# Block attention and mixture of experts: PSUM banks dealt to all products, the down product in eight pieces, products that nobody reads, and another order

**Profiler page.** One profiled execution on the slowest core, in us unless ns is written; L12 is line 12 of the kernel. 1 busy time (PEld: TensorE's weight loads), 2 busy tenths in 40 slices (PEclk: granted clock), 3 DMA queues, 4 the chain that ended last, 5 costly groups with the idle time before them and its releaser, 6 DMA issues. The chain is left out here.

```text
span 478.0 us, 10033 instructions
## 1 busy us (share of the span) xinstructions
PE 418.3 (88%) x3616; PEld 389.3 (81%) x3616; DVE 320.6 (67%) x872; ACT 183.8 (38%) x409; POOL 166.9 (35%) x274
## 2 busy tenths in 40 slices
PE   0566559979599999998999998999899999997876
...
PEclk9965567999889999998799999999999999999897
...
GB/s 177 156 179 160 147 194 52 94 101 74 134 70 57 36 132 29 51 95 126 13 12 57 58 145 21 55 34 131 61 23 1 57 0 24 23 2 1 23 0 23
DMA packets 30380, 33.81 MB, mean 71 GB/s; under 512 B 2596, under 2 KB 25124, under 8 KB 30140
## 3 DMA queue, kind: packets, MB, share of 16 engines
...
## 5 line engine op out<-in xcount | busy, mean ns | idle before, releaser
L792 PE MATMUL PO<-VB,PT 128*128 128x68 f32 x768 | 96.6, 277 | 0.7 <-DVE oblk L605 0.7
L792 PEld LDWEIGHTS PO<-VB,PT 128*128 128x128 f32 x768 | 91.9, 194 | 2.3 <-issue 2.1
L528 POOL TENSOR_TENSOR hid<-gsil,ups 128x256 f32<-128x256 f32 x64 | 47.1, 737 | 108.0 <-DVE ups L684 107.0
L594 DVE TENSOR_REDUCE nmax<-SA 128x12 f32<-128x384 f32 x128 | 65.2, 550 | 26.8 <-PE SA L756 26.4
L700 PE MATMUL X<-x_h,wgu_h 128*128 128x256 f32 x256 | 77.2, 302 | 1.8 <-DVE ups L684 1.7
L426 ACT ACTIVATE PT<-SB 128x384 f32<-128x384 f32 x128 | 56.1, 489 | 55.7 <-PE PO L792 28.1
L700 PE MATMUL X<-x_l,wgu_h 128*128 128x256 f32 x256 | 73.0, 285 | 0.0
L700 PE MATMUL X<-x_h,wgu_l 128*128 128x256 f32 x256 | 72.8, 285 | 0.0
L753 PE MATMUL SA<-KS,QS 96*128 96x256 bf16 x128 | 39.5, 309 | 21.5 <-DMA KS<-parts_d 14.3
L605 DVE TENSOR_TENSOR oblk<-PO,linv 128x192 f32<-128x192 f32 x128 | 54.6, 505 | 2.2
L534 POOL TENSOR_TENSOR hid_l<-hid,hid_h 128x256 fp32r<-128x256 f32 x64 | 46.5, 736 | 22.4 <-ACT hid_h L458 22.2
...
## 6 DMA issues: line engine op xcount, KB each, us to landing
...
```

Source lines behind the costliest of these rows:

```text
L528: nc.gpsimd.tensor_tensor(hid[k % 2][:, :], gsil[k % 2][:, :], ups[k % 2][:, :], ALU.mult)\
L594: nc.vector.tensor_reduce(nmax[:, 0:NC_, h], SA[h % 2][:, 0:SC] .rearrange("p (c s) -> p c s", s=BS), AX.X, ALU.max, negate=True)\
L792: last = pe.matmul(o[:, dst:dst + PW], PT[k % 2][:, n, src:src + P], v[:, t, 2 * k + n, :], start=True, stop=True)
```

**Old kernel.**

- median of three runs: 478.05 us
- the profiled execution's own time: 479.83 us
- its span in the profile: 478.0 us
- mean granted TensorE clock: 0.925
- TensorE products: 418.3 us busy (88%), 3616
- VectorE: 320.6 us busy (67%)
- ScalarE: 183.8 us busy (38%)
- GpSimd: 166.9 us busy (35%)

**Reference program.**

```python
x = x + attn(layernorm(x))
x = x + ffn(layernorm(x))

# attn: 16 heads of 16, 8 blocks of 32 keys
scores = einsum('bhsd,bhjkd->bhsjk', q, kb) * 0.25      # masked above the diagonal
w = softmax(scores)                                      # over the 32 keys of a block
w = w * include                                          # blocks up to the query's own
out = einsum('bhsjk,bhjkd->bhsd', w, vb)
return (out / (norm + 1e-06)) @ Wo.T

# ffn: 8 experts, the best 2 of each token
probs = softmax(x @ router_gate.T); topk_scores, ids = top_k(probs, 2)    # scores then sum to 1
gate, up = (x @ gate_up[e])[..., 0::2], (x @ gate_up[e])[..., 1::2]
out += score_e * ((up * silu(gate)) @ down[e])
```

**Patch.** Four things are changed together.

1. The eight banks belong to no stage. A table (BANKS) names the bank of each unit of PE_ORDER, and of each head of A and B, and a unit waits until the bank's last user has been read.
2. The down product is eight units, one for each expert, of six matmuls each (both halves of the tokens). They add into one bank, which a product of one row of zeros by 512 columns clears first. A piece waits for its own expert's hidden rows alone, and the hidden rows of the next image wait for the piece that reads theirs.
3. Ahead of 11 units TensorE issues products of a bfloat16 identity with 384 columns of a table, into the bank that the unit then writes: 158 in all. Nobody reads them.
4. All five lists are in another order. The gate products and down pieces of image 0 also wait only for the weights of their own expert, not for all.

The bank table, the other lists and the renaming of banks in the code that reads them are left out here.

```diff
 PE_ORDER = """
...
-    PV7.6 sb6.2 gu6.0-1 PV7.7 sb6.3 gu6.2-3 oT7 gu6.4 wo7 gu6.5-7 x2T7 rt7 lt7 dn6.0-1 sT7 sb7.0-2 gu7.0-1 sb7.3
-    gu7.2-7 dn7.0-1
+    B7.7 PV7.6 dn5.2 sT6 dn5.3 PV7.7 dn5.4 sb6.0 gu6.0-1 oT7 dn5.5-7 sb6.1 gu6.2-3 wo7 sb6.2 gu6.4-5 sb6.3
+    gu6.6-7 x2T7 dn6.0-1 rt7 dn6.2 lt7 dn6.3-7 sT7 sb7.0 gu7.0-1 sb7.1 gu7.2-3 sb7.2 gu7.4-5 dn7.0-1 sb7.3
+    gu7.6-7 dn7.2-7
 """
...
+UNREAD = """
+    xT0.0*41 q0.0*8 xT1.0*23 q1.0*8 xT2.0*26 q2.0*8 mT0.0*24 xT3.0*7 rt7.0*1 sT7.0*9 sb7.0*3
+"""
...
-PER = {"A": 8, "B": 8, "PV": 8, "dn": 2, "gu": 8, "sb": 4}
+PER = {"gu": 8, "sb": 4}
...
-def shared_banks():
-
-    order = [u for u in units(PE_ORDER) if u[0] in SHARED]
-    bank = {u: n % 2 for n, u in enumerate(order)}
-    before = {u: order[n - 2] for n, u in enumerate(order) if n >= 2}
+def deal():
+
+    digits = iter(int(c) for c in BANKS if not c.isspace())
+    bank, before, last = {}, {}, {}
+    for stage, b, k in units(PE_ORDER):
+        if stage == "dn" and k:
+            bank[stage, b, k] = bank[stage, b, 0]
+            continue
+        for n in (2 * k, 2 * k + 1) if stage in ("A", "B") else (k,):
+            user = bank[stage, b, n] = next(digits)
+            if user in last:
+                before[stage, b, n] = last[user]
+            last[user] = stage, b, n
     return bank, before
...
-        SA = [pb(f"SA{n}") for n in range(2)]
-        SB = [pb(f"SB{n}") for n in range(2)]
-        PO = [pb(f"PO{n}") for n in range(2)]
-        X = [pb(f"X{n}") for n in range(2)]
+        banks = [pb(f"bank{n}") for n in range(8)]
...
                 if stage == "hs":
                     act.wait_ge(hid_done, at(b, NE, k + 1))
-                    wait(act, ready["dn"], at(b, TT))
+                    wait(act, ready["dn"], at(b, NE, k + 1 - NE))
...
                 if stage == "dx":
-                    bank = x_bank("dn", b, k)
-                    dve.wait_ge(ready["dn"], at(b, TT, k + 1))
+                    bank = bank_of("dn", b)
+                    dve.wait_ge(ready["dn"], at(b, NE, NE))
...
+            def wait_until_free(stage, b, k):
+
+                if (stage, b, k) not in BEFORE:
+                    return
+                s, b, k = BEFORE[stage, b, k]
+                if s == "A":
+                    pe.wait_ge(a_max, at(b, NH, k + 1))
+                elif s == "B":
+                    pe.wait_ge(exp_done, at(b, NH, k + 1))
+                elif s == "PV":
+                    pe.wait_ge(pv_drained, at(b, 8, k + 1))
+                elif s in ("q", "k"):
+                    pe.wait_ge(rest_done, at(b, 2, 1 if s == "q" else 2))
+                elif s == "wo":
+                    pe.wait_ge(x1_done, at(b, TT, TT))
+                elif s == "dn":
+                    pe.wait_ge(drained["dn"], at(b, TT, TT))
+                else:
+                    pe.wait_ge(drained[s], at(b, PER.get(s, 1), k + 1))
+
+            def unread_products(stage, b, k):
+
+                for n in range(N_UNREAD.get((stage, b, k), 0)):
+                    pe.matmul(bank_of(stage, b, k)[:, 0:3 * P], ident_b, tables_b[:, :, :].rearrange("p a n -> p (a n)"),
+                              start=True, stop=True)
...
                     for h in (2 * k, 2 * k + 1):
-                        if h >= 2 or b > 0:
-                            pe.wait_ge(a_max, at(b, NH, h - 1))
-                        bank = SA[h % 2]
+                        wait_until_free("A", b, h)
+                        bank = bank_of("A", b, h)
...
                 if stage == "gu":
-                    if b == 0 and k == 0:
-                        pe.wait_ge(lo_split, N_GU)
+                    if b == 0:
+                        pe.wait_ge(lo_split, N_WO + k + 1)
...
                 if stage == "dn":
+                    if b == 0 and k == 0:
+                        pe.wait_ge(sel_loaded, 16)
                     if b == 0:
-                        pe.wait_ge(lo_split, N_DN)
-                    pe.wait_ge(hid_lo, at(b, NE, NE))
-                    last = three_products(bank[:, 0:H], lambda a, e: (hid_h, hid_l)[a][:, e, P * k:P * (k + 1)],
-                                          lambda a, e: (wdn_h, wdn_l)[a][:, e, :], range(NE), True, True)
+                        pe.wait_ge(lo_split, N_GU + k // 2 + 1)
+                    if k == 0:
+
+                        pe.matmul(bank[:, :], sel[0:1, 1, :], sel[0:1, 2:6, :].rearrange("r e n -> r (e n)"),
+                                  start=True, stop=False)
+                    pe.wait_ge(hid_lo, at(b, NE, k + 1))
+                    for t in range(TT):
+                        last = three_products(bank[:, H * t:H * (t + 1)],
+                                              lambda a, e: (hid_h, hid_l)[a][:, e, P * t:P * (t + 1)],
+                                              lambda a, e: (wdn_h, wdn_l)[a][:, e, :], (k,), False,
+                                              k == NE - 1 and t == TT - 1)
                     last.then_inc(ready["dn"], 1)
```

More of the change, by code:

```diff
@@ L65 @@
 SP_ORDER = """
[L66 to L69, removed]
+    xres0 w0.0 xload1 w0.1-2 qP0 w0.3 kP0 w0.4 xload2 w0.5 stack0 qP1 w0.6 kP1 w0.7 xload3 stack1 w0.8 mS0
@@ L70 @@
+    xload4 w0.9 qP2 kP2 w0.10-11 mS1 w0.12 stack2 xload5 xres1 qP3 kP3 mS2 stack3 qP4 xres2 kP4 mS3 stack4
+    xload6 dx0.1 dx0.0 xload7 qP5 xres3 kP5 mS4 stack5 dx1.1 dx1.0 qP6 xres4 kP6 mS5 stack6 dx2.1 dx2.0 qP7
+    xres5 kP7 mS6 stack7 dx3.1 dx3.0 xres6 mS7 dx4.1 dx4.0 xres7 dx5.1 dx5.0 dx6.0-1 dx7.0-1
 """
 ACT_ORDER = """
-    w0.0-1 xS0 w0.2 qS0 kS0 w0.3 vS0 w0.4 xS1 w0.5 qS1 kS1 w0.6 vS1 w0.7 xS2 w0.8 qS2 kS2 w0.9-10 mS0 w0.11-14
-    ex0.0-2 mS1 ex0.3-7 ex1.0 vS2 xS3 ex1.1 oS0 qS3 ex1.2 kS3 ex1.3-7 x2S0 vS3 mS2 oS1 xS4 lS0 qS4 top0 kS4
@@ L74 @@
[L74 to L78, removed]
@@ L84 @@
-    th5.5 ex7.2 hs5.5 th5.6 ex7.3 th5.7 x2S6 hs5.6-7 ex7.4 lS6 ex7.5 top6 ex7.6 sS6 ex7.7 bS6.0-2 th6.0-1 hs6.0
-    bS6.3 hs6.1 th6.2-3 oS7 hs6.2-3 th6.4 hs6.4 th6.5-6 hs6.5 th6.7 x2S7 hs6.6-7 lS7 top7 sS7 bS7.0-2 th7.0-1
-    bS7.3 hs7.0-1 th7.2-3 hs7.2 th7.4 hs7.3 th7.5 hs7.4 th7.6 hs7.5 th7.7 hs7.6-7
+    w0.0-1 xS0 w0.2 qS0 kS0 w0.3 vS0 w0.4 xS1 w0.5 qS1 kS1 w0.6 vS1 w0.7 xS2 w0.8 qS2 kS2 w0.9 mS0 w0.10-11
+    ex0.0-2 mS1 ex0.3 w0.12-13 ex0.4-7 w0.14 xS3 ex1.0-1 oS0 vS2 qS3 kS3 ex1.2 x2S0 ex1.3 lS0 ex1.4-5 top0 mS2
@@ new lines @@
+    ex1.6-7 sS0 xS4 bS0.0 vS3 th0.0-1 qS4 bS0.1 hs0.0 th0.2 hs0.1 th0.3 ex2.0 bS0.2 th0.4 hs0.2 th0.5 oS1
+    hs0.3-5 kS4 ex2.1 bS0.3 th0.6-7 x2S1 ex2.2 hs0.6-7 ex2.3-5 lS1 ex2.6 mS3 ex2.7 top1 sS1 vS4 bS1.0 th1.0-1
+    oS2 xS5 hs1.0-1 qS5 bS1.1 th1.2-3 hs1.2-3 ex3.0 bS1.2 th1.4-5 hs1.4 kS5 ex3.1 hs1.5 bS1.3 th1.6-7 x2S2 ex3.2
+    hs1.6-7 ex3.3-5 lS2 ex3.6 mS4 ex3.7 top2 xS6 sS2 vS5 bS2.0 th2.0-1 oS3 hs2.0-1 qS6 bS2.1 th2.2-3 hs2.2-3
+    ex4.0 bS2.2 th2.4-5 hs2.4-5 kS6 ex4.1 bS2.3 th2.6-7 x2S3 ex4.2 hs2.6-7 ex4.3-5 lS3 ex4.6 mS5 ex4.7 top3 xS7
@@ new lines @@
+    sS3 vS6 th3.0 bS3.0 th3.1 oS4 hs3.0-1 qS7 bS3.1 th3.2-3 hs3.2-3 ex5.0 bS3.2 th3.4-5 hs3.4-5 kS7 ex5.1 bS3.3
+    th3.6-7 x2S4 ex5.2 hs3.6-7 ex5.3-5 lS4 ex5.6 mS6 ex5.7 top4 sS4 bS4.0 th4.0-1 oS5 hs4.0-1 bS4.1 th4.2-3
+    hs4.2-3 ex6.0 bS4.2 th4.4-5 hs4.4 ex6.1 hs4.5 bS4.3 th4.6-7 x2S5 ex6.2 hs4.6-7 ex6.3-4 lS5 ex6.5 mS7 ex6.6
+    top5 ex6.7 sS5 bS5.0 th5.0-1 oS6 hs5.0-1 vS7 bS5.1 th5.2-3 hs5.2 ex7.0 hs5.3 th5.4 bS5.2 th5.5 ex7.1 hs5.4
+    bS5.3 hs5.5 th5.6-7 x2S6 ex7.2 hs5.6-7 ex7.3-4 lS6 ex7.5-6 top6 ex7.7 sS6 bS6.0 th6.0-1 oS7 hs6.0-1 bS6.1
@@ L87 @@
+    th6.2-3 hs6.2 bS6.2 hs6.3 th6.4-5 bS6.3 hs6.4 th6.6 hs6.5 th6.7 x2S7 hs6.6 lS7 hs6.7 top7 sS7 bS7.0 th7.0-1
+    hs7.0 bS7.1 th7.2 hs7.1 th7.3 hs7.2 bS7.2 th7.4 hs7.3 th7.5 hs7.4 bS7.3 hs7.5 th7.6-7 hs7.6-7
 """
 POOL_ORDER = """
-    z0.0-1 ln0 qP0 kP0 ln1 qP1 kP1 ln2 qP2 kP2 ln3 ms0 ln4 ms1 qP3 ln5 kP3 res0 ms2 qP4 top0 kP4 res1 ln6 hp0.0
-    hl0.0 hp0.1 hl0.1 hp0.2 ms3 hl0.2 hp0.3 hl0.3 hp0.4 hl0.4 hp0.5 hl0.5 hp0.6 hl0.6 hp0.7 hl0.7 qP5 top1 hp1.0
-    hl1.0 kP5 ln7 hp1.1 hl1.1 hp1.2 hl1.2 res2 hp1.3 hl1.3 hp1.4-5 hl1.4 ms4 hl1.5 hp1.6-7 hl1.6-7 top2 hp2.0
@@ L92 @@
[L92 to L96, removed]
+    z0.0-1 ln0 qP0 kP0 ln1 qP1 kP1 ln2 ms0 ln3 qP2 kP2 ms1 ln4 res0 qP3 kP3 ms2 top0 ln5 hp0.0-1 hl0.0-1 qP4
@@ new lines @@
+    hp0.2-3 hl0.2 hp0.4 hl0.3 hp0.5 hl0.4-5 res1 kP4 hp0.6-7 hl0.6-7 ms3 top1 hp1.0-1 hl1.0-1 ln6 qP5 hp1.2-3
+    hl1.2-3 res2 hp1.4 hl1.4 hp1.5 ln7 kP5 hl1.5 hp1.6-7 hl1.6-7 ms4 top2 hp2.0-1 hl2.0-1 qP6 hp2.2-3 hl2.2-3
+    res3 hp2.4-5 hl2.4-5 kP6 hp2.6-7 hl2.6-7 ms5 top3 hp3.0-1 hl3.0-1 qP7 hp3.2-3 hl3.2-3 res4 hp3.4-5 hl3.4-5
+    kP7 hp3.6-7 hl3.6-7 ms6 top4 hp4.0-1 hl4.0-1 hp4.2-3 hl4.2-3 res5 hp4.4-5 hl4.4-5 hp4.6-7 hl4.6-7 ms7 top5
+    hp5.0-1 hl5.0-1 hp5.2-3 hl5.2 res6 hl5.3 hp5.4-5 hl5.4-5 hp5.6-7 hl5.6-7 top6 hp6.0-1 hl6.0-1 hp6.2-3
@@ L97 @@
+    hl6.2-3 res7 hp6.4-5 hl6.4 hp6.6 hl6.5 hp6.7 hl6.6-7 top7 hp7.0-1 hl7.0 hp7.2 hl7.1 hp7.3 hl7.2 hp7.4 hl7.3
+    hp7.5 hl7.4-5 hp7.6-7 hl7.6-7
 """
 DVE_ORDER = """
```

(105 more changed lines are left out.)

36 lines of the change are left out of this document (5 added, 31 removed), and 6 rows, old and new, of the table BANKS.

**Outcome.** Faster: a run takes 5.1% less time than it did.

| | before | after |
|---|---|---|
| median | 478.88 us (475.59 to 488.76, 4 runs) | 452.69 us (452.19 to 455.95, 4 runs) |
| ratio | | 0.949, 95% interval 0.941 to 0.957 |
| span of the profiled execution | 478.0 us | 450.4 us |
| mean granted TensorE clock | 0.925 | 0.981 |
| TensorE products | 418.3 us busy (88%), 3616 | 429.7 us busy (95%), 3782 |

The account below looks back on a forecast made before the run. The bound depends on the stage, with TensorE the limit from 144 us; about 96 us are lost, nearly all in the start, low-clock stretches and the end. 478 - 7 - 8 - 7 + 2 = 456 us, 80% range 440 to 473.

Parts of the forecast that it names:

- the start: From 36 to 48 us, TensorE waiting for rows and stacks at 0.59 clock: unread products hold the clock, recovering 7 us.
- the middle: Half clock behind a late stack and a similar dip around 130 us: eight banks let TensorE run ahead, 8 us together.
- the end: Last down product, 48 matmuls after the last hid_l: in eight pieces only 6 remain behind it, so 7 us go.
- the zero products: Eight added products with one row of 512 columns, about 0.25 us each, cost 2 us.
- TensorE is the limit from 144 us on: In 144 to 192 us TensorE is busy 46.97 of 48 us, 0.106 us of span a product.
- The other side: Three more 4 us middle dips, start delayed 10 us: 480 us or more; slower by over 2% given 0.06.

**Why the prediction was right, and where its terms were not.**

The forecast was 456 us (440 to 473), made of 7 us less in the start, 8 in the middle, 7 in the end and 2 added. Measured were 452.7 us against 478.9. Only the terms for the end and the zero products held. That the total came within 4 us is luck: the term for the start was 5.5 us too large and the one for the middle 9.8 us too small.

The main cause of the gain is the new order, with the down product in eight pieces that it spreads over the list. From 120 to 384 us TensorE had been idle for 12.4 us, 8.9 of them in waits for stacks, and is now never idle. With dealt banks and pieces but the old order the kernel took 473.8 us (465.7 in its fastest run), with the new order as well 452.8, both without unread products: the order is worth 13 to 21 us. With the new order but the down product as one sum it took 467.5 us, so the pieces are worth 14.8 us there. In the old order none of the parts gained alone: banks alone 479.9 us, pieces alone (standing together) 482.6, unread products alone 486.4, against about 478. Banks and pieces together in it were 4 us faster by the medians and 12 by the fastest run, and what the dealt banks give in the new order no run shows.

1. **TensorE is the limit from 144 us on: right.** From 144 to 192 us it was busy 48.00 of 48 us after the change, and from 240 to 384 us a product took 0.108 us before and 0.107 after. No product became faster; the gain is idle time and half clock taken away.

2. **The start, 7 us: wrong, about 1.5 us.** I reasoned that unread products hold the clock while TensorE waits for rows and stacks, and that this gives some of the time back. They hold it for a time (1.00 from 36 to 48 us, where it was 0.59), but by 120 us the kernel was only 14 products, 1.5 us, ahead. The first transpose began at 17.8 instead of 10.2 us behind 41 unread products, and the first score product at 45.2 instead of 45.5 us, when the stacks had landed. Without any unread product the changed kernel took 452.75 us against 452.69. There the first score product came at 44.2 us, and by 72 us 288 products were done, against 282 that are read with them, though the mean granted clock to that point was 0.83 against 0.97. From 72 to 84 us the clock was 0.50 in both. So before 72 us TensorE was not what others waited for; it waited itself, for rows and transfers. The Trainium skill (TensorE: Matmul & The Clock Gate, HAM oscillation — how this bites in real kernels) counts the penalty of half clock as half of the throttled time; by that, the unread products should have paid. Here the kernel without them had a clock of 0.73 from 24 to 48 us and 0.77 from 48 to 72 us and the same total, so in this stretch the measurement decides, and no gain of the higher clock shows in it.

3. **The middle, 8 us: too small, 17.8 us, and for the most part by another mechanism.** I priced the half clock of one dip behind a late stack (41 products in 8 us at 0.50 clock) and its like near 130 us, and put the idle time itself at nothing. It was the larger part: 12.4 us from 120 to 384 us, against 5.4 left for half clock. The waits for stacks, 14.3 us over the whole span, I had laid to the start; 8.9 us of them lie from 120 to 384 us, 2.7 of these behind 240 us, where no dip of the clock points to them. By the count of products the gain is 6.6 us from 120 to 144 us, 7.2 from 144 to 240 us and 4.0 from 240 to 384 us. I had also given the credit to banks that let TensorE run ahead. The banks alone changed nothing (ratio 0.999): TensorE works its list strictly in order, so a free bank doesn't help while the next unit waits for its stack. What fits the traces is the distance in the list, though no run changed it alone. Between the projection k of an image and its first score product the old list has some 200 other products for images 3 and 5, the new one about 330 and 390; the wait for stacks fell from 14.3 to 2.8 us. When images 3 and 5 of the old kernel loaded no stacks, its two faster runs took 467.6 and 469.0 us against 477.1, and TensorE's wait for stacks in the middle fell from 8.9 to 2.7 us, so late stacks explain about half of the middle. Some 8 us come through the pieces of images 0 to 5: with the down product gathered into one sum for all images the kernel took 467.5 us, for the last two alone 459.35, and in the first of these TensorE waited again for the split scores (3.2 us) and their copy (1.6 us) from 120 to 384 us, waits that the changed kernel doesn't have.

4. **The end, 7 us: right.** I reasoned that only six products would stay behind the last part of the hidden rows (`hid_l`), where 48 had stood. From the last tanh, which follows the last gate product, to the end it was 13.9 us and is 7.1, so 6.8 us; the last `hid_l` ended at 446.3 us and the last product at 447.4. The experiment agrees: with the down products of the last two images alone put back to one sum the kernel took 459.35 us, 6.7 us more, and a 3.6 us wait for the last `hid_l` and then 7.47 us for 48 products were back.

5. **The zero products, 2 us: about right, though no run leaves them out alone.** One of them took 0.32 us in the chain of the end, so eight take 2.6 us; I had 0.25 us each. That one is enough for both halves of the tokens fits the Trainium skill (PSUM — Partial Sum Buffer, The four PSUM rules): a first product of a group resets the accumulation state of the whole bank, so two sums that are open at once in one bank cannot each begin with their own. No run here had that. In the runs with the down product gathered, the two sums of a bank stand one behind the other, and each begins with its own first product and without a zero product.

6. **The other side did not come.** I feared three more dips of 4 us in the middle and 10 us lost in the start by the unread products. The delay of the first transpose was real, 7.6 us, but it was absorbed before the first score product. In the old order the unread products did cost time: alone they made it 486.4 us, ratio 1.015 (1.002 to 1.029). There too the first score product came only 0.7 us later; the loss came behind it. 24 of the unread products stand there behind a wait for the stack of image 1, which ended at 65.1 us, and took 5.86 us on top of it. In the new order the same 24 stand ahead of that wait and help to fill it: they ran from 50.9 to 55.0 us, and the stack was awaited until 60.8.

By the counts, 1.5, 17.8 and 6.8 us make 26.1 of the 27.6 us between the two spans; the rest lies between 384 us and the last tanh.
